# Routing a mixture of experts by pair of experts instead of by single expert

**Trace summary.** How to read it: one execution, slowest core, us unless ns; L and a number is a source line. 1 busy time by engine, 2 the same in 40 slices (tenths; PEclk the granted TensorE clock), 3 DMA queues, 4 the chain that set the end, 5 groups by cost and what they waited for, 6 DMA issues and landing times.

```text
span 926.1 us, 22548 instructions
## 1 busy us (share of the span) xinstructions
PE 759.5 (82%) x6614; PEld 658.1 (71%) x6615; DVE 590.5 (64%) x2268; ACT 439.4 (47%) x711; POOL 595.1 (64%) x618
## 2 busy tenths in 40 slices
PE   4689898998999989998866459999999998898600
PEld 4577787777887777877654249999898897787600
DVE  4367777977778877788674615555555554666724
ACT  1455666655666556666453024444444443344200
POOL 2111477777777777777757737777777776777700
PEclk9799999999999999999997769999999998999955
DMA  7000111212211223211111323333333337888798
GB/s 263 22 22 22 48 53 38 57 57 59 60 33 56 55 59 85 49 32 39 38 36 42 96 69 107 106 104 104 104 104 105 105 103 175 217 201 225 185 185 220
DMA packets 104378, 86.54 MB, mean 93 GB/s; under 512 B 12791, under 2 KB 94117, under 8 KB 104056
## 3 DMA queue, kind: packets, MB, share of 16 engines
q1 hardware_dynamic: 77468, 45.61, 20.1%
q0 software_dynamic: 16192, 31.30, 11.2%
q10 hardware_dynamic: 10651, 8.90, 3.0%
HBM read 44.78 MB, written 42.32 MB: 94 GB/s over the span
## 4 chain that ended last, share of the span: by engine, by line
PE 37%; DVE 19%; issue 15%; ACT 8%; POOL 7%; DMA 7%; SPq 4%; DVEq 1%; POOLq 1%; ACTq 0%
PE bank L1299 7%; PE bank L1034 5%; PE bank L1035 4%; PE bank L1036 4%; POOL results L485 4%; ACT xn L585 3%; PE bank L1183 3%; DVE stats L713 3%; POOL routed L437 3%; SPq L385 3%; PE bank L1159 3%; DVE split L816 2%; DMA results<-state,x_in 2%; PE bank L1277 2%; DVE top_idx L847 2%
## 5 line engine op out<-in xcount | busy, mean ns | idle before, releaser
L437 POOL DMA_INDIRECT routed<-rows,dst x256 | 268.5, 1049 | 114.2 <-issue 113.3
L485 POOL DMA_INDIRECT results<-state,x_in x190 | 188.6, 993 | 76.0 <-issue 52.8
L656 ACT COPY q_t<-bank 128x512 f16<-128x512 f16 x125 | 73.3, 586 | 189.2 <-PE bank L1277 184.8
L1034 PE MATMUL bank<-q_t,w_h 128*128 128x256 f16 x500 | 137.8, 276 | 0.2 <-issue 0.2
L1035 PE MATMUL bank<-q_t,w_h 128*128 128x256 f16 x500 | 137.4, 275 | 0.0
L1036 PE MATMUL bank<-q_t,w_l 128*128 128x256 f16 x500 | 137.4, 275 | 0.0
L992 DVE TENSOR_TENSOR q_dec<-q_t,bank 128x512 f32<-128x512 f32 x63 | 43.2, 686 | 67.6 <-ACT q_t L663 50.9
L992 DVE TENSOR_TENSOR xn_t<-q_dec,bank 128x512 f32<-128x512 f32 x62 | 42.6, 687 | 64.2 <-ACT q_dec L663 63.3
L1003 DVE TENSOR_SCALAR state<-bank,x_in 128x128 f32<-128x128 f32 x190 | 58.0, 346 | 21.3 <-PE bank L1299 11.2
L1034 PE MATMUL bank<-xn_t,sw_h 128*128 128x480 f16 x128 | 48.9, 382 | 26.3 <-DVE hid L742 24.8
L485 POOL DMA_INDIRECT results<-state,ret_t x60 | 58.3, 972 | 18.3 <-issue 17.4
(11 more groups left out here) (158 smaller groups left out, 1889.5 us busy)
## 6 DMA issues: line engine op xcount, KB each, us to landing
x_in<-routed SPq DMA_DIRECT2D x95, 132.0 KB
x_in<-x_t SPq DMA_DIRECT2D x16, 480.5 KB, 3.5
xn<-results SPq DMA_DIRECT2D x14, 420.0 KB
xn_dec<-results SPq DMA_DIRECT2D x12, 420.0 KB
out<-resid ACTq DMA_DIRECT2D x10, 420.0 KB
routed<-rows,dst POOLq DMA_INDIRECT x256
ret_t<-routed SPq DMA_DIRECT2D x30, 132.0 KB, 2.2
results<-state,x_in POOLq DMA_INDIRECT x190
```

Source lines behind the costliest of these rows:

```text
L437: nc.gpsimd.indirect_dma_start(routed, bass.IndirectOffsetOnAxis(dst[v][:, n:n + 1], 0), rows[v][:, k, j, :], None, bounds_check=ROWS - 1, ...
L485: nc.gpsimd.indirect_dma_start(results, bass.IndirectOffsetOnAxis(xg[v][:, j, C:C + 1].bitcast(I32), 0), y_s[v % YS][:, j, :], None, bound ...
L656: nc.scalar.copy(xg_t[v % 2], P_T[v % 2][:].bitcast(F16)[:, 0:2 * R].rearrange("p (h r) -> p h r", h=2)).then_inc(xg_t_ready, 1)
L1034: nc.tensor.matmul(to, w_high, x[:, 0, :], start=True, stop=False)
```

**Timings so far.**

| what | value |
|---|---|
| time, median of 3 runs | 926.18 us |
| time of the profiled execution | 927.95 us |
| span of the profiled execution | 926.1 us |
| mean granted TensorE clock | 0.936 of full |
| TensorE busy, 200 to 300 us (dense stage) | 92.94 of 100 us |
| TensorE busy, 520 to 560 us (between the stages) | 16.26 of 40 us |
| TensorE busy, 590 to 700 us (slot stage) | all of it |
| TensorE busy, 700 to 870 us (slot stage, with adding back) | 158.92 of 170 us |
| TensorE busy, 890 to 926 us | 0 |
| VectorE busy, 200 to 300 us | 81.05 of 100 us |

**Reference program.**

```python
h = _L0_tok_ref(x)                                  # (16, 939, 128)
h = h + _L0_attn_ref(_layernorm(h), ...)
h = h + _L0_ffn_ref(_layernorm(h), ...)

def _L0_ffn_ref(x, gate_w, biases, w1, w3, w2, sw1, sw3, sw2):   # 8 experts, top 2, hidden 256
    xt = x.reshape(-1, 128)
    shared = silu(xt @ sw1) * (xt @ sw3) @ sw2
    scores = xt @ gate_w.T
    _, idx = top_k(scores + biases, 2)
    topv, _ = top_k(scores, 2)
    p = sigmoid(topv); p = p / sum(p, -1)
    h = silu(einsum('td,edh->eth', xt, w1)) * einsum('td,edh->eth', xt, w3)
    y = einsum('eth,ehd->etd', h, w2)
    comb = einsum('tk,tke->te', p, one_hot(idx, 8))
    return einsum('te,etd->td', comb, y) + shared
```

**Change tried.** Tokens are sorted by the pair of their two experts (28 pairs, 14 regions that grow from one or the other end), each sent once. A row grows from 132 to 260 words: the halves, the place, both shares, and the token's sum of residual and shared expert. A slot has 128 rows; both experts' layers are run on it, the two results are weighed and added to the residual, and the slot is written indirectly into the output. There are 145 slots. `results`, the loads back, the adds and the stores from SBUF are gone. The first slot table is made from the counts of 14 batches, during the dense stage, on all partitions and turned by transposes; the second one after the last batch. 28 fill writes of one slot each close the regions before the seventh slot is loaded.

```diff
-SUB = 2
-R = SUB * P
-ROW = C + 4
-SLOTS = (TOP * B * FRAMES + E * (R - 1)) // R
+R = P
+WA, WB, RES = C + 1, C + 2, C + 4
+ROW = RES + C
+PAIRS = [(a, b) for a in range(E) for b in range(a + 1, E)]
+NP = len(PAIRS)
+SLOTS = (B * FRAMES + NP * (R - 1)) // R
+CUT = 14
...
 # SyncE
+            def fill_ends():
+                sp.wait_ge(fill_row_ready, 1)
+                for c in range(0, NP, 4):
+                    for row in table_entries(mybir.EngineType.SP, fill_row, c, 4, ROWS - R):
+                        sp.dma_start(routed[bass.ds(row, R), :], filler[:]).then_inc(filler_sent, 16)
...
+                    if isinstance(t, int) and t == RING - 2:
+                        fill_ends()
...
-                    sp.dma_start(xg[v], routed[bass.ds(row, R), :].rearrange("(j p) w -> p j w", p=P)).then_inc(xg_loaded[v], 16)
+                    sp.dma_start(xg[v], routed[bass.ds(row, R), :]).then_inc(xg_loaded[v], 16)
...
 # GpSimd, dense stage and slot stage
-                    send_rows(*s5, range(9))
+                    for j in range(TILES):
+                        nc.gpsimd.indirect_dma_start(routed, bass.IndirectOffsetOnAxis(dst[v][:, j:j + 1], 0),
+                                                     rows[v][:, j, :], None, bounds_check=ROWS - 1,
+                                                     oob_is_err=False).then_inc(rows_sent[v], 16)
...
-                    for j in range(SUB):
-                        nc.gpsimd.indirect_dma_start(results, bass.IndirectOffsetOnAxis(xg[v][:, j, C:C + 1].bitcast(I32), 0),
-                                                     y_s[v % YS][:, j, :], None, bounds_check=RESULTS - 1,
-                                                     oob_is_err=False).then_inc(y_sent[v], 16)
+                    nc.gpsimd.indirect_dma_start(out.rearrange("b f d -> (b f) d"), bass.IndirectOffsetOnAxis(xg[v][:, C:C + 1].bitcast(I32), 0),
+                                                 y_s[v], None, bounds_check=B * FRAMES - 1,
+                                                 oob_is_err=False).then_inc(y_sent[v], 16)
...
 # VectorE, slot stage
-                    for j in range(SUB):
-                        last = nc.vector.tensor_scalar(y_s[v % YS][:, j, :], P_Y[v % 2][:, j * C:(j + 1) * C],
-                                                       xg[v][:, j, C + 1:C + 2], None, ALU.mult)
-                    last.then_inc(ye_saved, 1)
+                    nc.vector.scalar_tensor_tensor(out=y_s[v], in0=P_Y[v % 2][:, 0:C], scalar=xg[v][:, WA:WA + 1],
+                                                   in1=xg[v][:, RES:RES + C], op0=ALU.mult, op1=ALU.add).then_inc(y_half, 1)
+                    dve.wait_ge(y_half, t + 1)
+                    nc.vector.scalar_tensor_tensor(out=y_s[v], in0=P_Y[v % 2][:, C:2 * C], scalar=xg[v][:, WB:WB + 1],
+                                                   in1=y_s[v], op0=ALU.mult, op1=ALU.add).then_inc(ye_saved, 1)
...
 # TensorE, routing of a batch (and VectorE's operations on it: 28 columns a tile for 8)
-                    nc.tensor.matmul(P_O[0:L, 0:TILES * E], before_s[:], assigned[:].rearrange("p j e -> p (j e)"), start=True, stop=False)
+                    nc.tensor.matmul(P_O[0:L, 0:TILES * NP], before_s[:], chosen[:].rearrange("p j e -> p (j e)"), start=True, stop=False)
...
 # TensorE, slot stage
                     for bank, made, w in ((P_E1, e1_psum, 0), (P_E3, e3_psum, HID)):
-                        for hc in range(HC):
-                            at = bass.ds(expert[n % 4 + 3] * 2 + (w + hc * C), C)
-                            last = split_product(bank[v % 2][:, hc * R:(hc + 1) * R], w13_h[:, at], w13_l[:, at], xg_t[v % 2])
+                        for x in range(2):
+                            for hc in range(HC):
+                                cols = bass.ds(expert[2 * (n % 4 + 1) + x] * 2 + (w + hc * C), C)
+                                last = split_product(bank[v % 2][:, (x * HC + hc) * R:(x * HC + hc + 1) * R], w13_h[:, cols], w13_l[:, cols], xg_t[v % 2])
                         last.then_inc(made, 1)
...
-                    for j in range(SUB):
+                    for x in range(2):
                         for hc in range(HC):
-                            at = bass.ds(expert[n % 4 + 2] + hc * C, C)
-                            last = nc.tensor.matmul(P_Y[v % 2][:, j * C:(j + 1) * C], hid_e[v % 2][:, hc, j * P:(j + 1) * P],
-                                                    w2_s[:, at], start=(hc == 0), stop=(hc == HC - 1))
+                            cols = bass.ds(expert[2 * (n % 4) + x] + hc * C, C)
+                            last = nc.tensor.matmul(P_Y[v % 2][:, x * C:(x + 1) * C], hid_e[v % 2][:, (x * HC + hc) * R:(x * HC + hc + 1) * R],
+                                                    w2_s[:, cols], start=(hc == 0), stop=(hc == HC - 1))
                     last.then_inc(ye_psum, 1)
```

More of the change, by code:

```diff
@@ L141, in audio_tower @@
         idx_f = sb("idx_f", [L, TILES * TOP])
[L142 to L152, removed]
+        lohi = sb("lohi", [L, TILES, 2])
+        code = sb("code", [L, TILES])
+        order = sb("order", [L, TILES, 2, TOP])
+        chosen = sb("chosen", [L, TILES, NP], BF16)
+        assigned_sum = sb("assigned_sum", [L, NP])
+        taken = sb("taken", [L, NP], BF16)
+        taken_cut = sb("taken_cut", [L, NP], BF16)
+        place = sb("place", [L, TILES, NP])
+        place_sum = sb("place_sum", [L, TILES])
+        dst = [sb(f"dst{u}", [L, TILES], I32) for u in range(2)]
+        rows = [sb(f"rows{u}", [L, TILES, ROW]) for u in range(2)]
         top_val = sb("top_val", [L, TILES * TOP])
@@ L172, in audio_tower @@
         causal_s, before_f = masks_s[:, 0:L + 1], masks_s[:, L + 1:2 * L + 1]
[L173 to L178, removed]
+        pad_idx_s = route_s[:, 0:TILES * TOP]
+        pad_dst_s = route_s[:, TILES * TOP:TILES * TOP + TILES]
+        codes_s, sign_s, base_s = (route_s[:, TILES * (TOP + 1) + n * NP:TILES * (TOP + 1) + (n + 1) * NP] for n in range(3))
         coef = hid[0][:].rearrange("p a b -> p (a b)")[:, 0:5 * C].rearrange("p (n c) -> p n c", n=5)
@@ L189, in audio_tower, with part_of_spare @@
-        hid_e = [buf[:, 0:HC * R].rearrange("p (c r) -> p c r", c=HC) for buf in (q_dec[1], xn_t[0])]
+        spare = resid[:].rearrange("p b n -> p (b n)")
+        at = [0]
+        def part_of_spare(words):
+            at[0] += words
+            assert at[0] <= (CUT - 5) * TILES * C
+            return spare[:, at[0] - words:at[0]]
+        xg = [part_of_spare(ROW) for n in range(RING)]
+        y_s = [part_of_spare(C) for n in range(RING)]
+        xg_t = [part_of_spare(C).bitcast(F16).rearrange("p (h r) -> p h r", h=2) for n in range(2)]
@@ new lines, in audio_tower @@
+        gate_e = [part_of_spare(2 * HC * C) for n in range(2)]
+        hid_e = [part_of_spare(2 * HC * C) for n in range(2)]
+        tables_s = part_of_spare(2 + 5 * ENTRIES + 2 * NP)
+        slot_no_s = tables_s[:, 0:2]
+        step_s, home_s = (tables_s[:, 2 + n * ENTRIES:2 + (n + 1) * ENTRIES] for n in range(2))
+        change_s = tables_s[:, 2 + 2 * ENTRIES:2 + 5 * ENTRIES].rearrange("p (n e) -> p n e", n=3)
+        fill_sign_s, fill_base_s = (tables_s[:, 2 + 5 * ENTRIES + n * NP:2 + 5 * ENTRIES + (n + 1) * NP] for n in range(2))
@@ new lines, in audio_tower @@
+        counts = part_of_spare(NP)
+        count_i = part_of_spare(NP).bitcast(I32)
+        full_i = part_of_spare(NP).bitcast(I32)
+        full_f = part_of_spare(NP)
+        tiles_f = part_of_spare(2 * NP)
+        tiles_end = part_of_spare(1 + 2 * NP)
+        first_row = part_of_spare(1 + ENTRIES)
+        change = part_of_spare(4 * ENTRIES).rearrange("p (n e) -> p n e", n=4)
+        reached = part_of_spare(ENTRIES)
+        weighed = part_of_spare(4 * ENTRIES).rearrange("p (n e) -> p n e", n=4)
@@ L191, in audio_tower @@
+        found = part_of_spare(4)
+        ones_w = part_of_spare(2 * NP)
+        slot_row = part_of_spare(TABLE)[0:1].bitcast(I32)
+        slot_w = part_of_spare(2 * TABLE)[0:1].bitcast(I32).rearrange("p (t x) -> p t x", x=2)
+        fill_f = part_of_spare(NP)[0:1]
+        fill_row = part_of_spare(NP)[0:1].bitcast(I32)
         high, low = split[:, :, 0:C], split[:, :, C:2 * C]
@@ L194, in audio_tower @@
         stage_sw13 = resid[:, B - 5, 0:2 * HID]
[L196 to L201, removed]
         ps = [ctx.enter_context(nc.psum_tensor(f"bank{i}", [C, 512], F32)) for i in range(8)]
         P_H, P_TR, P_QR, P_G, P_O, P_A1, P_A3, P_S = ps
-        P_T, P_E1, P_E3, P_Y = (ps[0], ps[5]), (ps[1], ps[2]), (ps[3], ps[6]), (ps[4], ps[7])
+        P_T, P_E1, P_E3, P_Y = (ps[5], ps[0]), (ps[1], ps[2]), (ps[3], ps[6]), (ps[4], ps[7])
         P_TR16 = P_TR[:].bitcast(F16)
@@ L247, in audio_tower @@
         hid_e_ready, ye_psum, ye_saved = sem("hid_e_ready"), sem("ye_psum"), sem("ye_saved")
-        y_loaded = [sem(f"y_loaded{u}") for u in range(BACK)]
-        first_added, both_added = sem("first_added"), sem("both_added")
```

(177 more changed lines are left out.)

313 lines of the change are left out of this document (91 added, 222 removed).

**After the run.** Run time went up by 10.8%.

The changed kernel takes 1027.34 us (median of 4 runs, 1025.91 to 1031.02), the kernel before 926.88 us beside it; the ratio is 1.1079, 95% interval 1.1033 to 1.1125. The prediction was 874 us.

A forecast was written before the change was run, and what follows sets the result against it. TensorE was taken to bound both stages, with idle stretches between them and after the last slot. Slot start 518 + fill writes 10 + slots 338 + end 8 = 874 us, 8 times in 10 within 850 to 912.

The forecast's parts named there:

- Slots would start near 518 us: Between the stages: a table made ahead from 14 batches lets slots start right after the last batch's routing, 544.2 before.
- The 6 us by which the dense stage was to grow: Dense stage: routing has 28 columns a tile for 8, an estimated 0.4 us a batch, some 6 us in all.
- hold up the ring by 10 us: Early slot stage: 28 fill writes ahead of the seventh load delay the ring of slot loads, thought to cost 10 us.
- The 42 us of loading back and adding would vanish: Kernel's end: the 42 us of loading back and adding after the last write landed, at 883.8, go away.
- the end come 8 us after the last matmul: Kernel's end: the new kernel finishes some 8 us after its last matmul.
- 145 slots would take 338 us: Slot stage: 145 slots at 2.32 us take 336 us, 338 with filling the pipeline.
- The slot's price: One slot on TensorE: transposes 0.11, first layer 1.32, second layer 0.89 as before; 2.32 us, for 2.42 before.
- 24 products of 128 columns go 0.055 us apart: A slot's first layer: 24 products at the transposes' pace of 0.055 us take 1.32 us.
- The way to the other side: Slot's first layer: register-addressed weights miss the 0.055 us pace; at 0.08, slots take 2.92 us, end near 961; slower 0.12.

**Why the prediction was wrong.**

The main cause of the slowdown is that TensorE's instruction stream, not its matmuls, sets the pace of the new slots. With the expert weights at fixed columns, so that no addresses are computed and no table is read on TensorE, as many and as large matmuls took 886.5 us for the whole kernel (one run), 141 us less than the changed kernel's 1027.3. With fixed columns but the table reads kept it took 932.9 us (one run). So addresses from registers and table reads together cost the 141 us, 94.5 and 46.3 in this order. Each hides less where the other is there, so the split isn't fixed: in the other order it would be an estimated 145 x (2.70 - 2.40) = 44 us for the addresses, from the distance of slots that have no read, and 97 for the reads.

Point by point, by the profiled execution, whose span is 1029.2 us:

- Slots would start near 518 us, right after the last routing, for 544 before. They did start right behind it, at 510.8 us. The 6 us by which the dense stage was to grow, an estimate without a row behind it, did not come; its last routing matmul ended some 9 us earlier than before. TensorE's idle time for VectorE's product ahead of the shared expert's next matmul fell from 10.1 to 3.7 us between 200 and 400 us, and the change also moves one such product of each batch forward in VectorE's order. That this is the reason was not tested.
- The 28 fill writes would hold up the ring by 10 us. It was 9.9 us, but that is luck: the prediction gave the figure without a working, and the wait ends when SyncE has issued the writes, at 537 us, so that faster slots only wait longer. With fixed columns, where slots took about what was predicted, it was 15.2 us.
- The 42 us of loading back and adding would vanish, and the end come 8 us after the last matmul. Right: 7.4 us.
- 145 slots would take 338 us. This is the step that failed: they took 1021.8 - 510.8 - 9.9 = 501 us, 163 us more.

The slot's price, predicted at 2.32 us, was worked out from the engine alone. That 24 products of 128 columns go 0.055 us apart is true of the engine: it runs at 0.056 whenever products have been issued ahead, and a slot then takes 2.40 us (the second layer is 0.95 for 0.89, the rest as summed). But each of the eight weight addresses in the first layer brings two register instructions, and with its three products and their weight loads a group takes the sequencer 0.24 us. That was so before the change too, where the engine needed 0.33 us for a group of 256 columns and the stream had slack. Halving the columns and doubling the groups turned the order round: the engine needs 0.17 us. A slot became 2.70 us by the stream, and nothing was left to hide the table read of every fourth slot. The way to the other side that the prediction named, register-addressed weights that don't keep the pace, was this mechanism, at 0.08 us a product and 961 us in all; the stream takes 0.24 / 3 = 0.08. Slower was given a chance of 0.12, though the kernel before showed the two prices: 4 groups take the sequencer 4 x 0.24 = 0.96 us beside the engine's 1.31.

What the prediction did not have at all is the table read. It grew from 0.61 us for 8 registers to 2.44 us for 10, since the new tables start 12 bytes past a multiple of 16 in their buffer. One word of padding brought it to 1.08 us and the kernel from 1027.3 to 973.2 us; moving the tables of the kernel before off the multiple brought its reads to 2.07 us. The Trainium skill, Runtime: NRT & Kernel Launch, Instruction fetch mechanics, puts a TENSOR_LOAD at about 200 ns a register even in bulk. The unaligned reads here, of tables in SBUF, come near that, at 2442 / 10 = 244 and 874 / 4 = 218 ns; the aligned ones don't, at 1082 / 10 = 108 and 300 / 4 = 75 ns, and the measurement decides.

The idle time of 1.6 to 2.5 us behind each read, and the slot at half clock after it, look like the cause, but the half clock costs next to nothing and the idle time is only part of it. With the padding the granted clock was 1.00 from 540 us on and no slot ran at half clock, yet slots without a read still came 2.71 us apart and the kernel stayed 4.9% slower than before. The changed kernel itself shows it of the clock: four slots at the whole clock (0.98 from 865 to 879 us) took 13.88 us, with 2.73 and 2.71 us from slot to slot, and four slots at the same place of the loop with one at half clock (0.87 from 838 to 852 us) 13.93 us. Its four executions had mean granted clocks from 0.924 to 0.975 and times within 0.5% of each other. While the stream is the limit, an engine at half clock only works off what the stream would have made it wait for later.

**What to carry to other kernels.**

Price an instruction stream beside its engine: count register instructions, weight loads and matmuls a tile, take the distance of the sequencer's records in the present trace, and compare it with the engine's time for the new tile size. Half the columns halved the engine's time for a piece here (0.33 to 0.17 us) and left the stream's as it was (0.24 us); the slack that hid addresses and table reads went with it. In the timeline a stream that is too slow shows as idle time that is put down to issue, and as starts that move apart within a slot, and little of it as a loss of busy time (56.42 of 60 us were busy with the tables padded, at 2.71 us a slot for 2.40). Tables that a sequencer reads belong on a multiple of 16 bytes, in a buffer that is cut by hand above all; here one word of padding was worth 54 us.

**What was unexpected of the hardware.**

- A table read into registers depends on where the table starts: 4 registers 0.30 us on a multiple of 16 bytes and 0.87 us off it, on SyncE, in both kernels; on TensorE 8 registers 0.61 and 2.07, 10 registers 1.08 and 2.44. Places are counted from the start of the table's buffer; only multiples of 16 bytes and an offset of 12 were tried.
- TensorE's sequencer takes 0.24 us for a group of two register instructions, three weight loads and three matmuls, some 30 ns an instruction on average. With fixed columns, without the register instructions, a group takes it at most the engine's 0.17 us, also in the first slot, where TensorE had been waiting. The Trainium skill, Runtime: NRT & Kernel Launch, Instruction fetch mechanics, speaks of an issue floor of about 20 cycles an instruction; no run here shows it in cycles.
